# Sums of the last units by TensorE, and unit 8's scores right behind the first batch's tiles, in a transformer block on one core

**Profile.** How to read it: one execution, slowest core, us unless ns; L and a number is a source line. 1 busy time by engine, 2 the same in 40 slices (tenths; PEclk the granted TensorE clock), 3 DMA queues, 4 the chain that set the end, 5 groups by cost and what they waited for, 6 DMA issues and landing times.

```text
span 993.1 us, 15626 instructions
## 1 busy us (share of the span) xinstructions
PE 963.2 (97%) x5604; PEld 744.2 (75%) x5604; DVE 704.8 (71%) x1394; ACT 430.1 (43%) x761; POOL 675.9 (68%) x494
## 2 busy tenths in 40 slices
PE   7999999999999999998999999999999999999996
PEld 5776667676776677654878888888888888888885
DVE  7467777776886788788786777775827877777722
ACT  4566555454125555465344333322543443333242
POOL 5338787799328999982569766634886668666272
PEclk9999999999999999999999999999999999999999
DMA  7512333333412333231342211114232312211143
GB/s 248 158 46 76 79 81 82 94 88 85 133 53 67 86 86 82 65 92 35 137 138 75 95 65 64 64 43 148 85 117 96 107 64 85 85 64 64 34 151 135
DMA packets 49182, 90.70 MB, mean 91 GB/s; under 512 B 10448, under 2 KB 10960, under 8 KB 48848
## 3 DMA queue, kind: packets, MB, share of 16 engines
q1 hardware_dynamic: 48018, 88.66, 29.1%
q10 hardware_dynamic: 1086, 1.03, 0.4%
HBM read 55.84 MB, written 8.39 MB: 65 GB/s over the span
## 4 chain that ended last, share of the span: by engine, by line
PE 82%; DVE 12%; ACT 2%; issue 2%; DMA 1%; POOL 0%; SPq 0%; ACTq 0%; DVEq 0%; POOLq 0%
PE ps L1823 20%; PE ps L1825 20%; PE ps L1824 20%; PE ps L1921 7%; PE ps L1955 6%; PE ps L1895 6%; DVE ps L1448 2%; PE ps L1970 2%; PE ps L1929 1%; DVE xt_lo L1425 1%; DVE stats L1616 1%; DVE attn L1490 1%; DVE stats L1621 1%; DVE p_sum L1403 1%; DMA x_in<-x 1%
## 5 line engine op out<-in xcount | busy, mean ns | idle before, releaser
L1448 DVE CUSTOM_DVE_ANT_0 ps<-ps,mask_q 128x384 f32<-128x384 f32 (+7 forms) x256 | 190.0, 779 | 61.4 <-PE ps L1895 58.9
L1921 PE MATMUL ps<-q_stack,k_stack 98*128 98x512 f32 (+3 forms) x384 | 115.2, 378 | 3.5 <-DMA q_stack<-x_in 2.0
L1895 PE MATMUL ps<-k_stack,q_stack 96*128 96x512 f32 (+3 forms) x384 | 106.4, 359 | 0.7 <-DVE v L1439 0.6
L822 POOL TENSOR_TENSOR dn_lo<-dn_raw,dn_hi 128x512 fp32r<-128x512 f32 x48 | 66.3, 1383 | 42.8 <-ACT dn_hi L1209 42.8
L1895 PEld LDWEIGHTS ps<-k_stack,q_stack 96*128 96x128 f32 x384 | 66.1, 190 | 25.8 <-DVE m_full L1448 11.3
L1921 PEld LDWEIGHTS ps<-q_stack,k_stack 98*128 98x128 f32 x384 | 61.9, 189 | 28.7 <-issue 5.8
L867 POOL TENSOR_TENSOR gu_lo<-s_raw,gu_hi 128x1024 fp32r<-128x1024 f32 x27 | 64.9, 2402 | 22.7 <-ACT gu_hi L1280 22.7
L1303 ACT ACTIVATE silu<-ps 128x512 f32<-128x512 f32 x27 | 16.2, 599 | 141.5 <-DVE ps L1714 141.5
L1081 ACT ACTIVATE p_own<-ps 128x512 f32<-128x512 f32 x112 | 60.9, 598 | 31.0 <-PE ps L1921 19.5
L1081 ACT ACTIVATE x_in<-ps 128x512 f32<-128x512 f32 x112 | 60.9, 598 | 30.0 <-PE ps L1921 19.0
L863 POOL TENSOR_TENSOR a_lo<-gu_raw,a_hi 128x512 fp32r<-128x512 f32 x27 | 35.9, 1330 | 52.2 <-ACT a_hi L1273 52.0
(11 more groups left out here) (240 smaller groups left out, 2758.8 us busy)
## 6 DMA issues: line engine op xcount, KB each, us to landing
gu_raw<-gu_w SPq DMA_DIRECT2D x37, 512.0 KB, 3.6
dn_raw<-dn_w SPq DMA_DIRECT2D x48, 256.0 KB, 2.6
k_stack<-st_hi SPq DMA_DIRECT2D x128, 64.0 KB, 2.1
q_stack<-st_hi SPq DMA_DIRECT2D x120, 64.0 KB, 2.0
x_in<-x SPq DMA_DIRECT2D x24, 256.0 KB, 4.6
qk_raw<-qk_w SPq DMA_DIRECT2D x16, 256.0 KB, 3.0
k_stack<-st_lo SPq DMA_DIRECT2D x64, 64.0 KB, 2.0
x_dram<-firsts SPq DMA_DIRECT2D x16, 256.0 KB, 2.0
```

Of the source, the lines that this page charges most:

```text
L822: nc.gpsimd.tensor_tensor(dn_lo[:, s], dn_raw[:, s], dn_hi[:, s].bitcast(F32), ALU.subtract).then_inc(dn_split, 1)
L1448: nc.vector.tensor_tensor_reduce(out=scores, in0=scores, in1=mask_q[:, SEQ - (t + 1) * P:], scale=1.0, scalar=MASKED, op0=ALU.add, op1=ALU ...
L1895: last = nc.tensor.matmul(bank[:, 0:width], q_stack[0:QK_ROWS, s, h, t * P:(t + 1) * P], k_stack[0:QK_ROWS, s, h, half * CH:half * CH + wi ...
L1921: last = nc.tensor.matmul(bank[:, at_col:at_col + n * P], k_stack[0:ROWS, s, h, kt * P:(kt + 1) * P], q_stack[0:ROWS, s, h, t * P:(t + n) ...
```

**Timings so far.**

| | before |
|---|---|
| median of 3 runs | 997.32 us (995.51 to 997.4) |
| profiled execution | 994.97 us, span 993.1 us |
| TensorE busy | 963.2 us, 97% of the span |
| VectorE busy | 704.8 us, 71% |
| GpSimd busy | 675.9 us, 68% |
| ScalarE busy | 430.1 us, 43% |
| granted TensorE clock, mean | 0.998 |
| chain that ended last | PE 82%, DVE 12%, ACT 2%, issue 2%, DMA 1% |

**Task.**

```python
x = L0_attn_hidden_states                      # (2, 1024, 512), float32
q, k, v = (layernorm(x) @ w.T + b for w, b in ((q_w, q_b), (k_w, k_b), (v_w, v_b)))   # 16 heads of 32
scores = where(ki > qi, -inf, q @ k.T / sqrt(32))
attn = softmax(scores) @ v
x = x + layernorm(attn @ o_w.T + o_b)
gate, up = split(layernorm(x) @ w_gate_up.T)
x = x + layernorm((silu(gate) * up) @ w_down.T)
```

**Patch.** Between the batches, the maxima of unit 8 are turned and loaded ahead of the first batch's tiles, its first scores stand right behind the tiles, and the first four pieces of unit 10's projection stand singly between tiles. ScalarE takes the high part of the seventh tile ahead of its last root and of the exponential's first use.

In units 13, 14 and 15 some rounds are no longer added into p_sum: TensorE sums them straight from the exponentials with ones (rounds 7 and 8 of units 13 and 14, rounds 5 to 8 of unit 15). Units 14 and 15 score into three banks in turn, their sums of the unit before stand earlier, and they have fewer fillers. In the second batch's tiles, the first half of gate and up chunk 2 stands behind the eighth output tile. The computation is the same. Helpers that number banks and semaphores follow the new order and are left out of the diff.

```diff
-AFTER_TILE = {("O", 3): (1, WHOLE), ("T", 4): (2, WHOLE), ("T", 5): (3, ((0, 0, KT),)), ("T", 6): (3, ((1, 0, KT // 2),)),
+AFTER_TILE = {("O", 3): (1, WHOLE), ("O", 7): (2, ((0, 0, KT // 2),)), ("T", 4): (2, ((0, KT // 2, KT), (1, 0, KT))), ("T", 5): (3, ((0, 0, KT),)), ("T", 6): (3, ((1, 0, KT // 2),)),
               ("T", 7): (3, ((1, KT // 2, KT),))}
...
+BETWEEN = {("V", 2): (0,), ("T", 4): (1, 2), ("V", 6): (3,)}
...
+def maxima_ahead_of_sums(g):
+
+    return 2 if g + 2 == ALL_UNITS else EARLY
+
+
+def summed_by_pe(g):
+
+    return {ALL_UNITS - 3: (7, 8), ALL_UNITS - 2: (7, 8), ALL_UNITS - 1: (5, 6, 7, 8)}.get(g, ())
+
+
+def adds_ahead_of_pe(g):
+
+    return NADD * g + (5 if g + 1 == ALL_UNITS else 7 if summed_by_pe(g) else NADD)
...
+        def score_bank(g, r, h):
+
+            if g + 2 < ALL_UNITS:
+                return ST_BANK + h
+            return (ST_BANK, ST_BANK + 1, LATE_BANK)[(2 * r + h) % 3]
...
-                for r in (5, 6) if g + 2 == ALL_UNITS else (5, 6, 7):
+                for r in (5, 6) if summed_by_pe(g) else (5, 6, 7):
                     pool.wait_ge(p_ready, scored(g, r, 1))
                     pool.wait_ge(p_added, NADD * g + r)
                     nc.gpsimd.tensor_tensor(p_sum[:, :, CH:SEQ], p_sum[:, :, CH:SEQ], slot(r), ALU.add).then_inc(p_added, 1)
-                if g + 2 == ALL_UNITS:
+                if summed_by_pe(g):
...
-                if g + 1 < ALL_UNITS:
+                if g not in (UNITS, ALL_UNITS - 1):
...
+                    if r == 1 and g == UNITS:
+                        hi_of_qk(g + 3)
+                    if r == 0 and projected and g != UNITS:
...
+                if g + 1 == UNITS:
+                    load_maxima(UNITS)
...
-                    if t >= lag and (b + 1 < BATCH or t <= TT):
+                    if t >= lag and (t <= TT or b + 1 < BATCH and t == TT + 2):
                         hi_of_xt(b, t - lag, use_of("T", b, t - lag))
-                    if b + 1 == BATCH and t == TT:
+                    if t == TT:
                         hi_of_xt(b, t + 1 - lag, use_of("T", b, t + 1 - lag))
+                        if b + 1 < BATCH:
+                            hi_of_proj(UNITS + 2, 0)
                     if t <= TT:
                         slots = range(0 if t < TT else 1, 2 if t else 1)
                         root((1 + 2 * b) * TT + min(2 * t + 1, 2 * TT), slots[0], len(slots))
+                    if b + 1 < BATCH and t == TT:
+                        act.wait_ge(std_ready, TT + 1 + (b + 1) * (TT + 1))
+                        nc.scalar.activation(unused[:, :], eps[:, :], ACT.Exp)
...
-                    add_last(g - 1, (7,))
                     for k in range(KT - 2):
                         lo_of_part(BATCH - 1, k)
                 if ahead:
-                    maxima(g + 1, range(EARLY))
-                if projected:
+                    maxima(g + 1, range(maxima_ahead_of_sums(g)))
+                if projected and g != UNITS:
                     lo_of_proj(g + 2, 0)
                 if not ahead:
-                    vec.wait_ge(bank_full, use_of_sums(g - 1) + SUM_BANKS)
-                    add_up(g, lambda: (normalise(g - 1, None), lo_of_part(BATCH - 1, KT - 2)))
+                    normalise(g - 1, None)
+                    add_up(g)
+                    lo_of_part(BATCH - 1, KT - 2)
                 elif has_sums(g):
                     normalise(g - 1, None)
                 if ahead:
-                    maxima(g + 1, range(EARLY, REST_AFTER))
+                    maxima(g + 1, range(maxima_ahead_of_sums(g), REST_AFTER))
...
+                    negated(UNITS)
+                    max_rows(UNITS)
...
-                elif r > 5 and g + 1 == ALL_UNITS:
-                    keep_busy(LATE_BANK, 4)
                 for h in range(2):
-                    bank = ps[:, ST_BANK + h]
-                    if g or r:
-                        pe.wait_ge(p_ready, scored(g, r, h) - 2)
+                    bank = ps[:, score_bank(g, r, h)]
+                    if g + 2 < ALL_UNITS or (g + 2 == ALL_UNITS and r == 0):
+                        if g or r:
+                            pe.wait_ge(p_ready, scored(g, r, h) - 2)
+                    elif (g + 2, r, h) != (ALL_UNITS, 1, 0):
+                        pe.wait_ge(p_ready, scored(g, r, h) - 3)
...
+            def by_round(g, r, bank, left, start, stop):
+
+                p = firsts[:, FIRST.index(r)] if r in FIRST else p_ring[ring_slot(g, r)]
+                at_tile = 0
+                for kt, t, n in ROUNDS[r]:
+                    for half in range(SETS):
+                        mine = [q for q in range(t, t + n) if q in SET[half]]
+                        if not mine:
+                            continue
+                        j, jn = SET[half].index(mine[0]), len(mine)
+                        assert jn <= 2
+                        skip, apart = at_tile + mine[0] - t, mine[-1] - mine[0] or 1
+                        for h in range(2):
+                            rows = slice((half * 2 + h) * HD, (half * 2 + h + 1) * HD)
+                            moving = p[:, h].rearrange("p (j n) -> p j n", n=P)[:, skip:skip + (jn - 1) * apart + 1:apart]
+                            last = nc.tensor.matmul(ps[rows, bank, j * P:(j + jn) * P], left(kt, h), moving, start=start, stop=stop and kt == (7, 5)[half])
+                    at_tile += n
+                return last
...
+            def sums_of_round(g, r, start=False, stop=False):
+
+                pe.wait_ge(p_ready, scored(g, r, 1))
+                return by_round(g, r, use_of_sums(g) % RING, lambda kt, h: ones[:, :], start, stop)
+
+            def sums_of_added(g, fours, start, stop):
+
+                pe.wait_ge(p_added, adds_ahead_of_pe(g))
+                cols = slice(fours.start * 2 * P, fours.stop * 2 * P)
                 for half in range(SETS):
                     for h in range(2):
                         rows = slice((half * 2 + h) * HD, (half * 2 + h + 1) * HD)
-                        moving = p_sum[:, h].rearrange("p (a f n) -> p a f n", f=4, n=P)[:, :, FOUR[half]]
-                        last = nc.tensor.matmul(bank[rows, :], ones[:, :], moving, start=True, stop=True)
-                last.then_inc(bank_full, SUM_BANKS)
+                        moving = p_sum[:, h].rearrange("p (a f n) -> p a f n", f=4, n=P)[:, fours, FOUR[half]]
+                        last = nc.tensor.matmul(ps[rows, use_of_sums(g) % RING, cols], ones[:, :], moving, start=start, stop=stop)
+                return last
+
+            def total(g):
+
+                ring(use_of_sums(g))
+                rounds = summed_by_pe(g)
+                if rounds:
+                    sums_of_added(g, slice(1, 2), True, False)
+                    for r in rounds:
+                        last = sums_of_round(g, r)
+                    last.then_inc(p_added, NADD * (g + 1) - adds_ahead_of_pe(g))
+                sums_of_added(g, slice(0, 1 if rounds else 2), not rounds, True).then_inc(bank_full, SUM_BANKS)
...
-                if g:
+                if g and g != UNITS:
                     project_next(0, 0, 1, 2)
-                if projected:
+                if projected and g != UNITS:
...
-                    keep_busy(LATE_BANK, 6)
+                    keep_busy(LATE_BANK, 3)
+                    total(g - 1)
                 elif not projected:
                     keep_busy(LATE_BANK, 4)
                     transpose_maxima(g)
-                    keep_busy(LATE_BANK, 10)
-                maxima_of_next(0)
-                project_next(0, 3)
-                maxima_of_next(1, 2)
-                scores(g, 0)
-                maxima_of_next(3, 4, 5)
-                scores(g, 1)
-                if has_sums(g):
+                    keep_busy(LATE_BANK, 4)
+                    maxima_of_next(0, 1)
+                    total(g - 1)
+                    keep_busy(LATE_BANK, 4)
+                if g == UNITS:
+                    scores(g, 0)
+                    maxima_of_next(0, 1, 2)
+                    scores(g, 1)
+                    project_next(1, 0)
+                    maxima_of_next(3)
+                    scores(g, 2)
+                    project_next(1, 1)
+                    maxima_of_next(4, 5, 6)
+                elif projected:
+                    maxima_of_next(0)
+                    project_next(0, 3)
+                    maxima_of_next(1, 2)
+                    scores(g, 0)
+                    maxima_of_next(3, 4, 5)
+                    scores(g, 1)
+                else:
+                    scores(g, 0)
+                    maxima_of_next(2, 3)
+                    scores(g, 1)
+                    maxima_of_next(4, 5)
+                if has_sums(g) and projected:
...
+                    if not ahead:
+                        values(g, (5,))
+                        ring(use_of_sums(g))
+                        sums_of_round(g, 5, start=True)
                     maxima_of_next(15)
```

(91 more changed lines are left out.)

**Effect.** The kernel now needs 0.91% less time.

The changed kernel takes 988.25 us (median of 4 runs, 987.31 to 990.02) beside 997.36 us for the kernel before: a ratio of 0.9909, 95% interval 0.9889 to 0.9929, or 9.1 us less. The forecast was 991.3 us, with a range down to 988.3 us; the fall came out half as large again as the 6 us of the sum.

The account below looks back on a forecast made before the run. TensorE was taken to set the time in both places where the change acts. Gains of 3.5 us between the batches, 1.5 us in the last two units and 1 us in the tiles take 997.3 to 991.3 us, range 988.3 to 994.8.

Parts of the forecast that it names:

- the 6 us of the sum: Whole kernel: 3.5 us between the batches, 1.5 us in the last two units, 1 us in the tiles after.
- the part between the batches: Between the batches: sending maxima ahead removes a 1.1 us wait, and four projection pieces fill other waits; 3.5 us expected.
- the last units: Last two units of the attention: shorter waits and fewer fillers outweigh the matmuls added for sums; net 1.5 us gained.
- the tiles behind them: Tiles after the last two units: half a gate chunk moved forward fills most of 1.4 us of waits; 1 us gained.
- stands still only at the two ends of the attention: Where the change acts, TensorE was said to wait only between the batches and in the last two units.
- 4.6 of sums: Last two units: eight late rounds summed by ones-matmuls at about 0.57 us each add 4.6 us on TensorE.
- 2.2 of fillers: Last two units: 17 of 32 fillers at 0.13 us each go, taking 2.2 us off TensorE.
- 1.1 for the last add: Last two units: TensorE's 1.1 us for the last add is taken off.
- about 3 us of shorter waits: Last two units: waits around two maxima and the exponentials shrink by about 3 us, since the third score bank lets these run on.
- VectorE's chain of adds: Last two units: VectorE's serial adds, ending the unit in the chain of waits, go; TensorE's own work is nearly as long.
- The tiles kept their length: Between the batches: VectorE's tile chain keeps its length, with two new steps before it and a new subtraction after.
- strongest rival: Between batches, new steps delay VectorE's tiles 1.5 us; 4.6 us of added matmuls fill no wait; about 999.5 us, slower 0.04.

**Why the direction held and the size was too small.**

The main cause: all that stands outside the part between the batches was forecast at 2.5 us (1.5 in the last units, 1 in the tiles behind them) and is worth 4.9 us, because two gains stood at nothing in the forecast and a third was too small. The changed kernel with only the part between the batches undone took 991.69 us, the kernel before in the same job 996.58 us (0.9949, interval 0.9931 to 0.9967, which is 3.3 to 6.9 us). The part between the batches, put alone into the kernel before, gave 2.9 us (0.9968, interval 0.9953 to 0.9982), near the 3.5 us forecast. The two together are 7.8 us, inside the interval of the 9.1 us by which the changed kernel fell (7.1 to 11.1), so no further cause is needed. The stages of the traces say the same: 1.4 us in units 1 to 4, 2.2 in unit 15, 0.7 in the tiles and 1.0 at the end make 5.3 us, and 2.3 us between the batches with that part alone.

- **The step that failed: TensorE "stands still only at the two ends of the attention".** In units 1 to 4, in the middle of the first batch, it stood still 0.44 us each, 1.8 us in all, for VectorE's row maxima ahead of a transposition of two input tiles. The change takes three rounds of value products ahead of that transposition, and the waits are gone: these four units take 93.0 us in the four profiled kernels with the new order and 94.3 to 94.4 us in the four without it. The forecast put this 1.4 us at nothing, and the description of the change left the edit out.
- **The last units came out at 2.2 us for 1.5, by two errors that cancelled in part.** The forecast added 2.4 us of work on TensorE (4.6 of sums less 2.2 of fillers) and took off 4.1 us of waits (1.1 for the last add and about 3 of others; that makes 1.7 and not the 1.5 that it states). In units 14 and 15 TensorE's busy time fell by 0.3 us, from 36.7 to 36.4, and its idle time by 1.9 us, from 4.6 to 2.7. That the net lay near was luck.
- **The price of the added sums was too high.** Eight rounds were put at 0.57 us each, 4.6 us, by the value products of a round between scores. In the trace after, two rounds in a row take 0.85 us, so the eight are about 3.4 us by this estimate, 1.2 us less than forecast. What else made the added work vanish from TensorE's busy time is not assigned.
- **What the third score bank does was folded into "about 3 us of shorter waits".** The two waits around the maxima did not get shorter: the 1.1 us ahead of unit 15's turn became 1.4 us, and 0.9 us for the DMA in unit 14 became 0.9 us for VectorE. What shortened is unit 15 behind its turn, from 21.43 to 19.18 us, with TensorE busy 18.97 and 18.96 us of it: the gain is idle time alone. With two banks in the changed kernel this was 20.91 us; with the third bank alone in the kernel before it was not shorter at all (21.88 us, 0.4 us of it by a lower clock, and the time 1.0008 of before). The bank gives its 1.7 us only when VectorE's adds no longer hold ScalarE's buffers, and the sums on TensorE give 0.5 us without the bank. The forecast put the gain down to fewer waits, but did not see that the two halves need each other.
- **VectorE's chain of adds.** That it goes was right: TensorE's wait of 1.1 us for the last add is gone, and VectorE's share of the chain that ended last fell from 12 to 8%.
- **The tiles of the second batch.** The half gate chunk was put at 1 us. Alone it gave 1.5 us by the medians (0.9981, interval 0.9971 to 0.9991, which is 0.9 to 2.9 us); the trace shows 0.4 us up to the first down product and 0.3 us behind it.
- **The end of the kernel was not in the sum.** From VectorE's last add to the end of the span it is 2.4 to 2.5 us in all four kernels with the sums on TensorE and 3.3 to 3.5 us in the four without. The half chunk alone does not bring it (3.3 us). In the last 14 us the four kernels with 3.3 to 3.5 us have one or two DMA packets of the instruction queues, and the four with 2.4 to 2.5 us have none; whether these packets are the cause was not tried, and it stays open.
- **Between the batches, the size came out near, but as a difference of two terms that were not foreseen.** The tiles kept their length, as forecast: from the first output product to the last transposition 41.32 us before and 41.31 us after. The gain there is larger than 3.5 us: unit 8's first scores start 5.0 us earlier (293.79 for 298.79 us) and its first value products 5.2 us earlier (303.32 for 308.50 us). The four pieces (2.8 us), the waits of 1.1 us for the DMA and 0.3 us for ScalarE, and the transposition of the maxima (0.1 us) make 4.3 us of this; the rest is not assigned. But GpSimd did not come 5 us earlier. It adds up unit 8's exponentials and has a token sum of 2.4 us between the adds; the late add keeps a buffer, ScalarE waits 1.8 us, TensorE 1.3 us, and behind that TensorE ran at a granted clock of 0.50 for 3.5 us (part alone) or 6.7 us (profiled execution after). So unit 9 came 2.3 us earlier (part alone) or 1.1 us (profiled execution after), not 5.3 us. With that token sum moved by one unit the changed kernel took 985.39 us, 2.9 us less by the medians, and the stage came out 5.3 us shorter than before. So that an engine off the critical path sets when buffers come free was missing from the forecast. Its strongest rival, a VectorE chain delayed by the new steps, did not occur; the 999.5 us given for it does not follow from the terms named with it.

The Trainium skill (GPSIMD Engine Reference, "4.1 Engine selection") says that an elementwise add of two inputs is about twice as slow on GpSimd as on VectorE. The trace agrees: the 128x1024 add takes 2.38 us on GpSimd, and 1.23 us on VectorE in unit 15 before.

**What to carry to other kernels.**

Before a forecast says where the bottleneck engine stands still, list its waits over the whole span and every edit of the change against that list; here four waits of 0.44 us in units that the forecast did not look at were 1.4 us of the result. When a stage is pulled forward on the bottleneck engine, look at which engines free its buffers and whether they start as much earlier; here GpSimd did not, and 3 of 5 us were lost until one 2.4 us step was moved. Two changes that look like alternatives (another buffer, a shorter consumer) may be worth nothing or little singly and most of the gain together, so price them as a pair. Price added matmuls by a row in which the same ones follow each other, not by one that ends with a change to other work.

**What the runs showed of the hardware.**

In all three kernels in which TensorE waited 1.3 us in unit 8, a stretch at a granted clock of 0.50 (1.2 of 2.4 GHz) followed: 6.7 us in the profiled execution after, about 3.5 us in the two others, and none in the kernel in which that wait was taken away. In the kernel with the third bank alone 6.9 us of it began within a wait of 1.55 us in unit 15. Other waits of 1.1 to 1.5 us, ahead of the transposition of unit 15's maxima, were followed by such a stretch in one kernel (3.5 us) and not in the rest, so the wait alone does not decide it. The Trainium skill (TensorE: Matmul & The Clock Gate, "Part 1: The HAM clock gate") says that a monitor of the array's activity switches the clock between these two rates; the granted clock of 0.50 and 1.00 in the rows agrees with the two rates, and the monitor itself is in no row. Over all runs the mean granted clock was 0.993 for the kernel with the third bank alone, which had 12 fillers fewer and more waits, and 0.997 for the changed kernel.
